# Graph attention with a mixture of experts: the one-hot lookup of the destination terms in three bf16 parts instead of f32

## What was changed

`nodes` is split at the start of a pass into three bf16 parts whose sum is the f32 value (first the rounded value, then the rounded rest, then what is left). ST is written as bf16, and the lookup multiplies it with the 24 columns of the three parts instead of the 8 columns in f32. A new step on VectorE, `e_sum`, adds the three products of each number for a visit out of PSUM into `dest_sum`, which the small steps then read instead of PSUM. The number of lookup matmuls stays the same.

```diff
--- before.py
+++ after.py
@@ -584,12 +584,15 @@
         PER_PASS = (b_pstep, b_nodes, b_group, *b_dst, b_rows, b_S, b_ST, b_dest, b_estep, b_arg, b_p, b_msg, b_sum, b_acc, b_es, b_fstep, b_rden,
                     b_scaled, b_added, b_stats, b_var, b_root, b_ready, b_xn, b_xT_ps, b_xT, b_log_ps, b_log, *b_saved)
         assert sorted(one.num for one in PER_PASS) == list(range(b_pstep.num, b_saved[-1].num + 1))
-        PASS_STEPS = 8
+        PASS_STEPS = 12
+        THIRDS = 3
         FIN_STEPS = 2 * NB + (BULK + 1) * len(SPANS)
         SR = 8
         MR = 4
         with ExitStack() as ctx:
             nodes = sb(ctx, "nodes", [P, NT, SH])
+            nodes_rest = sb(ctx, "nodes_rest", [P, NT, SH])
+            node_thirds = sb(ctx, "node_thirds", [P, NT, THIRDS, SH], BF16)
             decided = sb(ctx, "decided", [P, NT, HEADS])
             pass_tmp = sb(ctx, "pass_tmp", [P, NT, HEADS])
             passes_left = sb(ctx, "passes_left", [P, 32])
@@ -597,8 +600,9 @@
             ring = sb(ctx, "ring", [P, RING, G, ROW])
             es_edge = sb(ctx, "es_edge", [P, 4, G, HEADS])
             S = sb(ctx, "S", [P, MR, G, P])
-            ST = sb(ctx, "ST", [P, MR, G * P])
+            ST = sb(ctx, "ST", [P, MR, G * P], BF16)
             dst_bc = sb(ctx, "dst_bc", [P, ROWS, G * P], BF16)
+            dest_sum = sb(ctx, "dest_sum", [P, 4, G, SH])
             earg = sb(ctx, "earg", [P, 4, 3, G * HEADS])
             msg = sb(ctx, "msg", [P, MR, G, ROW])
             psE = [ps(ctx, f"psEb{i}") for i in range(SR // BANKED)]
@@ -613,7 +617,7 @@
 
             def dest_of(s):
 
-                return psE[s // BANKED][:, (s % BANKED) * G * SH:(s % BANKED + 1) * G * SH]
+                return psE[s // BANKED][:, (s % BANKED) * G * THIRDS * SH:(s % BANKED + 1) * G * THIRDS * SH]
             block = ctx.enter_context(nc.Block())
 
             @block.sync
@@ -656,7 +660,7 @@
 
                     for at in range(PAIRED):
                         sp.wait_ge(b_dst[at], 16 * len(range(at, PAIRS, PAIRED)))
-                    for done, total in ((b_group, GROUPS), (b_rows, PAIRS), (b_S, VISITS), (b_ST, VISITS), (b_dest, VISITS), (b_estep, 3 * VISITS),
+                    for done, total in ((b_group, GROUPS), (b_rows, PAIRS), (b_S, VISITS), (b_ST, VISITS), (b_dest, VISITS), (b_estep, 4 * VISITS),
                                         (b_arg, VISITS), (b_p, VISITS), (b_msg, VISITS + 1), (b_sum, VISITS), (b_acc, VISITS), (b_es, VISITS),
                                         (b_fstep, FIN_STEPS), (b_rden, NB), (b_scaled, NT), (b_added, NB), (b_stats, NT), (b_var, len(SPANS)),
                                         (b_root, len(SPANS)), (b_ready, len(SPANS)), (b_xn, NT), (b_xT_ps, NT), (b_xT, NT), (b_log_ps, NT), (b_log, NT),
@@ -709,6 +713,10 @@
                                                              in1=pass_tmp[:, :, :], op0=ALU.mult, op1=ALU.max))
                     pass_step(nc.vector.scalar_tensor_tensor(out=nodes[:, :, HEADS:SH], in0=decided[:, :, :], scalar=FAR,
                                                              in1=pass_tmp[:, :, :], op0=ALU.mult, op1=ALU.add))
+                    pass_step(nc.vector.tensor_copy(node_thirds[:, :, 0, :], nodes[:, :, :]))
+                    pass_step(nc.vector.tensor_tensor(nodes_rest[:, :, :], nodes[:, :, :], node_thirds[:, :, 0, :], ALU.subtract))
+                    pass_step(nc.vector.tensor_copy(node_thirds[:, :, 1, :], nodes_rest[:, :, :]))
+                    pass_step(nc.vector.tensor_tensor(node_thirds[:, :, 2, :], nodes_rest[:, :, :], node_thirds[:, :, 1, :], ALU.subtract))
                     pass_step(nc.vector.tensor_scalar(level[:, :], level[:, :], LEVEL, None, ALU.subtract))
 
                     pass_step(nc.vector.tensor_scalar(passes_left[:, 0:1], passes_left[:, 0:1], 1.0, None, ALU.subtract))
@@ -740,28 +748,32 @@
                         nc.vector.tensor_tensor(S[:, s % MR, :, :], over(iota_f[:, 0:P].unsqueeze(1), [P, G, P]),
                                                 over(psP[s % 2][:, G * HEADS:G * HEADS + G].unsqueeze(2), [P, G, P]), ALU.is_equal).then_inc(b_S, 1)
 
+                    def e_sum(v, s, r):
+
+                        dve.wait_ge(b_dest, min(v + BANKED - s % BANKED, VISITS))
+                        nc.vector.tensor_reduce(dest_sum[:, s % 4, :, :], dest_of(s).rearrange("p (g k c) -> p g c k", g=G, k=THIRDS),
+                                                AX.X, ALU.add).then_inc(b_estep, 1)
+
                     def e_add(v, s, r):
                         dve.wait_ge(b_es, v + 1)
-                        dve.wait_ge(b_dest, min(v + BANKED - s % BANKED, VISITS))
-                        dest = dest_of(s).rearrange("p (g c) -> p g c", g=G)
+                        dve.wait_ge(b_estep, 4 * v + 1)
                         nc.vector.tensor_tensor(earg[:, s % 4, 0, :].rearrange("p (g h) -> p g h", g=G),
-                                                es_edge[:, s % 4, :, :], dest[:, :, 0:HEADS], ALU.add).then_inc(b_estep, 1)
+                                                es_edge[:, s % 4, :, :], dest_sum[:, s % 4, :, 0:HEADS], ALU.add).then_inc(b_estep, 1)
 
                     def e_lrelu(v, s, r):
-                        dve.wait_ge(b_estep, 3 * v + 1)
+                        dve.wait_ge(b_estep, 4 * v + 2)
                         nc.vector.scalar_tensor_tensor(out=earg[:, s % 4, 1, :], in0=earg[:, s % 4, 0, :], scalar=SLOPE,
                                                        in1=earg[:, s % 4, 0, :], op0=ALU.mult, op1=ALU.max).then_inc(b_estep, 1)
 
                     def e_shift(v, s, r):
-                        dve.wait_ge(b_estep, 3 * v + 2)
-                        dest = dest_of(s).rearrange("p (g c) -> p g c", g=G)
+                        dve.wait_ge(b_estep, 4 * v + 3)
                         nc.vector.tensor_tensor(earg[:, s % 4, 2, :].rearrange("p (g h) -> p g h", g=G),
                                                 earg[:, s % 4, 1, :].rearrange("p (g h) -> p g h", g=G),
-                                                dest[:, :, HEADS:SH], ALU.subtract).then_inc(b_estep, 1)
+                                                dest_sum[:, s % 4, :, HEADS:SH], ALU.subtract).then_inc(b_estep, 1)
 
                     def e_clamp(v, s, r):
 
-                        dve.wait_ge(b_estep, 3 * v + 3)
+                        dve.wait_ge(b_estep, 4 * v + 4)
                         nc.vector.tensor_scalar(earg[:, s % 4, 0, :], earg[:, s % 4, 2, :], 0.0, None, ALU.min).then_inc(b_arg, 1)
 
                     settled = [0]
@@ -833,7 +845,7 @@
                             dve.wait_ge(b_acc, v)
                         at = acc[:, bass.ds(tile, 1), :].rearrange("p o c -> p (o c)")
                         nc.vector.tensor_tensor(at, at, psM[s % 2][:, 0:ROW], ALU.add).then_inc(b_acc, 1)
-                    written_out(VISITS, SR, [(look_up, AHEAD + 1), (e_add, AHEAD), (make_ST, 0), (e_lrelu, AHEAD),
+                    written_out(VISITS, SR, [(e_sum, AHEAD), (look_up, AHEAD + 1), (e_add, AHEAD), (make_ST, 0), (e_lrelu, AHEAD),
                                                        (accumulate, AHEAD + 1 + MSG_TO_ACC), (e_shift, AHEAD), (one_hot, AHEAD + 1),
                                                        (e_clamp, AHEAD), (message, AHEAD + 1), (finish, None)], steps=FINISH)
                     dve.wait_ge(b_acc, VISITS)
@@ -924,8 +936,8 @@
                         if s % BANKED == 0 and not early(v, SR):
                             pe.wait_ge(b_arg, v - SR + BANKED)
                         for c in range(G):
-                            last = nc.tensor.matmul(dest_of(s)[:, c * SH:(c + 1) * SH], ST[:, s % MR, c * P:(c + 1) * P],
-                                                    nodes[:, bass.ds(tile, 1), :].rearrange("p o c -> p (o c)"),
+                            last = nc.tensor.matmul(dest_of(s)[:, c * THIRDS * SH:(c + 1) * THIRDS * SH], ST[:, s % MR, c * P:(c + 1) * P],
+                                                    node_thirds[:, bass.ds(tile, 1), :, :].rearrange("p o k c -> p (o k c)"),
                                                     start=True, stop=True)
                         last.then_inc(b_dest, 1)
 
```

## What the kernel has to compute

```python
z = jnp.einsum('ni,hid->nhd', h, W)            # 4 heads of 64
es = jnp.einsum('nhd,hd->nh', z, a_src)
ed = jnp.einsum('nhd,hd->nh', z, a_dst)
e = es[src] + ed[dst]
e = jnp.where(e >= 0, e, SLOPE * e)
m = jax.ops.segment_max(e, dst, num_segments=N)
ex = jnp.exp(e - m[dst])
denom = jax.ops.segment_sum(ex, dst, num_segments=N)
alpha = ex / denom[dst]
msg = alpha[:, :, None] * z[src]
out = jax.ops.segment_sum(msg, dst, num_segments=N)
```

## Where the time went without the edit

| | us |
|---|---|
| timed, median of 3 runs | 2771.41 |
| lowest and highest of them | 2768.65, 2774.7 |
| span of the profiled execution | 3426.8 |
| VectorE busy in it | 1684.5 |
| GpSimd busy in it | 1837.6 |
| TensorE matmul busy in it | 2313.2 |

### One profiled run, no edit

The page is one execution under the profiler, slowest core; times in us unless marked ns, Lnnn a source line. Parts: engine busy times, 40 slices in busy tenths (PEclk is TensorE's granted clock), DMA queues, the critical chain, the costliest instruction groups (busy, mean ns, idle before and its releaser), DMA issues. The chain is left out here.

```text
span 3426.8 us, 54564 instructions
## 1 busy us (share of the span) xinstructions
PE 2313.2 (68%) x10829; PEld 1980.6 (58%) x10830; DVE 1684.5 (49%) x4860; ACT 753.9 (22%) x2906; POOL 1837.6 (54%) x1951
## 2 busy tenths in 40 slices
PE   6556666566667576666666665656567774899997
PEld 4545555455556565555555554545456662699995
DVE  6544445444455444454544454545456666533335
ACT  4111111111111111111111111111114442455556
POOL 1655555555555565555555555555555531555556
PEclk9677777776777666777777777777776775899999
DMA  8333333333334333333333333333334430563337
GB/s 285 97 102 96 105 92 99 98 103 93 101 101 105 97 106 100 97 100 103 97 100 97 103 101 105 94 100 97 100 99 109 111 88 21 184 185 105 106 104 234
DMA packets 183059, 378.55 MB, mean 110 GB/s; under 512 B 38773, under 2 KB 86816, under 8 KB 182410
## 3 DMA queue, kind: packets, MB, share of 16 engines
q0 software_dynamic: 87744, 243.02, 26.5%
q1 hardware_dynamic: 72152, 111.89, 10.4%
q10 hardware_dynamic: 22898, 20.85, 2.3%
HBM read 341.68 MB, written 33.93 MB: 110 GB/s over the span
## 5 line engine op out<-in xcount | busy, mean ns | idle before, releaser
L681 POOL DMA_INDIRECT ring<-z_table,src_idx x1612 | 1543.3, 957 | 1186.6 <-DVE msg L821 677.8
L938 PE MATMUL psMb<-msg,S 128*128 128x260 f32 x3608 | 1269.1, 512 | 515.1 <-DVE msg L821 413.0
L938 PEld LDWEIGHTS psMb<-msg,S 128*128 128x128 f32 x3608 | 878.7, 256 | 693.2 <-DVE msg L821 425.9
L927 PEld LDWEIGHTS psEb<-nodes,ST 128*128 128x128 f32 x3608 | 612.3, 241 | 515.5 <-issue 475.2
L927 PE MATMUL psEb<-nodes,ST 128*128 x3608 | 558.0, 279 | 451.3 <-DVE earg L765 183.2
L835 DVE TENSOR_TENSOR acc<-acc,psMb 128x260 f32 x451 | 190.3, 422 | 1080.3 <-remote 820.6
L821 DVE TENSOR_TENSOR msg<-ring,psPb 128x1024 f32<-128x1024 f32 x451 | 546.5, 1212 | 8.1 <-issue 8.1
L866 ACT COPY es_edge<-ring 128x16 f32 x451 | 91.8, 204 | 1128.5 <-issue 1045.0
L873 ACT ACTIVATE msg<-earg 128x16 f32<-128x16 f32 x451 | 95.2, 211 | 1064.9 <-DVE earg L765 927.3
L740 DVE TENSOR_TENSOR S<-iota_f,psPb 128x512 f32<-128x512 f32 x451 | 306.4, 679 | 2.7 <-issue 2.7
L734 DVE TENSOR_SCALAR ST<-dst_bc,iota_p 128x512 f32 x451 | 221.5, 491 | 53.7 <-issue 49.7
(11 more groups left out here) (202 smaller groups left out, 1445.5 us busy)
## 6 DMA issues: line engine op xcount, KB each, us to landing
dst_bc<-dst_rows SPq DMA_DIRECT2D x202, 256.0 KB
ring<-z_table,src_idx POOLq DMA_INDIRECT x1612
w_all<-in_L_ffn_w_dram SPq DMA_DIRECT2D x32, 512.0 KB
b_sb<-in_L_ffn_b_dram ACTq DMA_DIRECT2D x108, 128.0 KB
got<-pair_rows SPq DMA_DIRECT2D x48, 256.0 KB, 4.5
z_table<-z_out SPq DMA_DIRECT2D x49, 130.0 KB, 7.1
norm_rows<-xnb ACTq DMA_DIRECT2D x49, 128.0 KB
acc<-in_x_turned_dram SPq DMA_DIRECT2D x12, 512.0 KB, 8.9
```

Of the source, the lines that this page charges most:

```text
L681: nc.gpsimd.indirect_dma_start(ring[:, s, c, :], None, z_table, bass.IndirectOffsetOnAxis(ap=at, axis=0)).then_inc(b_landed[s], 16)
L927: last = nc.tensor.matmul(dest_of(s)[:, c * SH:(c + 1) * SH], ST[:, s % MR, c * P:(c + 1) * P], nodes[:, bass.ds(tile, 1), :].rearrange("p ...
L938: last = nc.tensor.matmul(psM[s % 2][:, 0:ROW], S[:, s % MR, c, :], msg[:, s % MR, c, :], start=c == 0, stop=c == G - 1)
```

## Expected

The prediction took GpSimd's gathers in the edge stage to bound the kernel, with TensorE and VectorE changes hidden. The timed 2771 us plus 2 us for steps at the pass's start gave 2773 us, range 2764 to 2797 us.

## Measured

The edit saved 0.91% of the run time.

The changed kernel takes 2750.64 us (median), the one before 2773.03 us: a ratio of 0.9909, with a 95% interval of 0.9893 to 0.9925, so about 22 to 25 us faster.

The account below looks back on a forecast made before the run.

Parts of the forecast that it names:

- the gathers on GpSimd pace the edge stage: Edge stage: GpSimd's 1612 gathers set the pace of timed runs, between 79.4 and 2802.9 us in the profile.
- VectorE's long stalls in the first profile: Edge stage: 677.8 us of gathers waiting for VectorE's message step to free a ring slot, read as mostly the profiler's.
- the first span less those 678 us, 2749 us: Whole kernel before: profiled 3426.8 us minus 677.8 us of message waits gives 2749 us, within 22 us of the timed 2771.
- What is left of the stage, 2046 us: Edge stage without message waits: each gather's 0.95 us and the fixed gap behind it, 2046 us.
- the strongest way to be slower: Edge stage: VectorE still ends ring waits or its mask step delays gathers, 0.1 us a visit, 2816 us; slower 0.28.
- TensorE owes 3.2 us a visit: Edge stage: TensorE's 4 x (0.28 + 0.51) us a visit, 1427 us, stays hidden behind 2046 us of gathering.
- VectorE's reduction of about 0.25 us: Edge stage, each visit on VectorE: an added reduction over 96 elements, about 0.25 us, hidden.
- the cheaper mask: Edge stage, VectorE: the 0.50 us mask step may halve with two-byte output, about evening out the added reduction; hidden.
- Four steps at the start of the pass: Start of the pass, before TensorE may begin: four more steps over 392 elements, about 0.5 us each, some 2 us.
- Faster would need the 22 us: Edge stage: a gain would require the 22 us to come from waits on TensorE; chance of faster 0.17.

## Afterwards

### Why the prediction was wrong

Forecast were 2773 us, with a range of 2764 to 2797 us; measured were 2750.64 us against 2773.03 us before. The main cause of these 22 us: two effects on the stage in which GpSimd gathers the source rows, of nearly equal size, and a smaller one against them. Writing the one-hot mask `ST` as bf16 shortened the gathers themselves: with that alone the kernel before fell by about 14 us (ratio 0.9951), and the gathers' own time from 1557.4 to 1543.2 us. Making the lookup light on TensorE gave about 17 to 19 us more (from 2760.28 to 2742.04 us with the mask already in bf16, 2758.4 to 2739.3 us by the spans), by shorter waits of the gathers near the stage's end (from 1950 us to the last gather, 30.8 us of waits for messages with the mask alone and 13.5 us with the light lookup too). The summing step on VectorE, with the two further parts, took back 7 to 10 us.

- *In timed runs the gathers on GpSimd pace the edge stage, and VectorE's long stalls in the first profile are the profiler's.* Right. A second, undisturbed profile of the kernel before spans 2771.3 us, and its gathers wait 65 us for messages where the first profile had 678 us. That the first span less those 678 us, 2749 us, lies so near the 2750.64 us now measured is luck: it was meant as the time before the change.

- *What is left of the stage, 2046 us, is the gathers' fixed cost.* Wrong, and the first of the two failed steps. A gather takes 0.946 us in the median, but the mean was 957 ns in the first profile and 966 ns in the undisturbed one; 20 ns above the median for 1612 gathers are 32 us, and some 14 us of that was the doing of VectorE's mask step. A gather that starts 0.1 us behind the f32 mask step took 1.19 us, and 1.05 us with the bf16 mask, whose step runs 0.35 instead of 0.49 us; gathers that overlap no mask step were never over 1.0 us between 300 and 1900 us. The Trainium skill says in "SBUF — State Buffer", section "Who interferes with whom", that a `tensor_scalar` of VectorE can enter modes which hold a port pair that GpSimd shares, for the whole instruction, and that the order of issue decides who blocks. The trace agrees on the second, but for starts within about 0.1 us of each other: the long gathers start just behind a mask step (1.186 us on average with 0.3 to 0.4 us of it left), those that start with more of it left are hardly held (0.967 us), and a mask step that starts inside a gather lengthens it little (0.954 us). In which mode the step runs, and so that it is the port which holds the gathers, no run here shows. That the gathers shorten with the mask step is shown by the run with the mask alone in bf16: their busy time fell by 14.2 us, their idle time did not (523.4 and 525.0 us).

- *The two-byte mask step may hold up the gather's descriptor writing; that was part of the strongest way to be slower.* A mask step does hold gathers up, though no run shows that it is their descriptor writing. The sign was wrong: the f32 mask was already holding them up, more of them and for longer (80 gathers over 1.0 us between 300 and 1900 us, against 45 with the bf16 mask).

- *TensorE owes 3.2 us a visit, 1427 us in all, against 2046 us of gathers, so none of its saving lies on the path.* Wrong, the second failed step, in size and in kind. In size: the lookup and the sum have 3608 matmul records each for 451 visits, which is eight a visit and not four; the busy time in the same rows was 558 + 1269 = 1827 us. In kind: even 1827 us is less than 2046 us, but a total over the stage hides its end. Between 300 and 1900 us TensorE is in fact hidden, and no gather waits for a message beyond its fixed gap of 0.3 us. In the last 200 us, where VectorE and TensorE also close tiles, the visits' chain through TensorE ends part of the waits. The undisturbed trace of before shows such a wait (start, duration, engine, instruction, idle time before):

```profile
2069.48 1.71 PE L927 MATMUL psEb<-nodes,ST 128*128 x8
...
2071.05 3.60 PE L938 MATMUL psMb<-msg,S 128*128 128x260 f32 x8
...
2074.95 0.42 DVE L835 TENSOR_TENSOR acc<-acc,psMb 128x260 f32 x1 [2.47 <-PE psMb L938]
...
2075.11 0.96 PE L927 MATMUL psEb<-nodes,ST 128*128 x8
...
2075.92 2.00 PE L938 MATMUL psMb<-msg,S 128*128 128x260 f32 x8
...
2076.05 1.21 DVE L821 TENSOR_TENSOR msg<-ring,psPb 128x1024 f32<-128x1024 f32 x1
...
2080.47 1.21 DVE L821 TENSOR_TENSOR msg<-ring,psPb 128x1024 f32<-128x1024 f32 x1
...
2082.47 0.96 POOL L681 DMA_INDIRECT ring<-z_table,src_idx  x1 [4.07 <-DVE msg L821]
```

At 2069 us the lookup takes 1.71 us and the sum 3.60 us, against 0.96 and 2.00 us at 2075 us: the two levels of TensorE's clock, half speed first (the granted clock was 0.50 of full from 2069 to 2071 us, 0.59 on average from 2071 to 2075 us and 1.00 from 2075 to 2078 us). The sum starts as the lookup ends. VectorE waits 2.47 us for that sum before it can add it (at 2074.95) and goes on to its message. The delay isn't made up for by the next message (at 2080.47), with closing steps between, and the gather at 2082.47, which waits for that one, starts after 4.07 us of idle time instead of 0.3. The lookup is only a part of this one wait; the sum at half speed and the closing steps are the rest. What the lookup is worth is shown by a run: with an f32 lookup like before's put back on TensorE ahead of the new one, and nothing else changed, the gathers' waits for messages from 1950 us on rose from 15.8 to 36.6 us, VectorE's for the sum from 4.6 to 22.4 us, and the kernel took 2766.58 instead of 2750.64 us.

- *VectorE's reduction of about 0.25 us and the cheaper mask, 0.50 us and perhaps half, about even out, and both are hidden.* The reduction was sized right, 248 ns. The mask fell only from 511 to 375 ns, so a visit costs VectorE some 0.11 us more. That this is hidden was wrong: with the mask and one part of `nodes` in bf16, without the summing step, the kernel took 2742.04 us. In the profiles the stretch of gathers is 6.6 us shorter than with the step (2042.6 against 2049.2 us); another 3.3 us lie behind the last gather, where two runs with the step differ by 5.7 us (619.4 us, and 613.7 us with the lookup issued four times), so these need not be the step's. How much of it is the reduction and how much the two further parts wasn't taken apart.

- *Four steps at the start of the pass cost 2 us on the path, the only term that moved the forecast.* Their size is as worked out, 2.3 us; two of them in the trace after:

```profile
L717 DVE TENSOR_TENSOR nodes_rest<-nodes,node_thirds 128x392 f32<-128x392 f32 x1 | 0.6, 569 | 0.0
...
L718 DVE CAST node_thirds<-nodes_rest 128x392 bf16<-128x392 f32 x1 | 0.6, 561 | 0.0
```

They are not on the gathers' path. VectorE's first mask starts at 98.0 us after and at 95.7 us before, but no gather before 300 us waits for a message longer than its 0.3 us gap (after, from 70 to 300 us):

```profile
POOL ring L685 <- DVE msg L833: 1.8, 6, 0.3
```

- *Faster would need the 22 us between the timed 2771 us and the 2749 us without message waits to come from waits on TensorE.* In the undisturbed profile of before, the gathers' waits for messages come to about 25 us beyond their gaps (65.3 us less 134 gaps of 0.3 us), and the change took about 12 us of them; the rest of the gain came from a duration that the sum took for fixed. That the gain by the medians is 22 us as well is chance. The chances were 0.17 for faster and 0.55 for the same. By a bound of 2% the 0.9% gained counts as the same, but the time lies below the range of 2764 to 2797 us.

### What to carry to other kernels

Where an engine paces a stage with many equal instructions, compare the mean of one with its median: what lies above the median may be time that another engine causes, and the timeline shows which by what is running when a long one starts. Work that is hidden on average can still set the end: take the waits by stretches of the stage, and look at those where other work joins in before calling a saving worthless. Check a cost of a visit against the busy time of the group, since the count of records need not be the count of calls.

### What the runs showed that was not expected

The first profile of the kernel before was longer than the timed runs by 655 us, while a second of the same kernel agreed with them to 2 us; busy times agreed within about 5% (lookup 558.0 and 544.0 us, sums 1269.1 and 1209.5 us), idle times by no means (the gathers' waits for messages were 678 and 65 us). An f32 matmul leaves two records (3608 for 1804 issued), and the same lookup in bf16 one, with three times the columns; four bf16 ones took 0.26 us in the timeline where four f32 ones took 0.96 us. With each bf16 lookup issued four times, every further set of four matmuls cost only 0.1 us (from 121.4 to 257.7 us for 451 visits).
